# A fused bottleneck block: units of 512 columns across clips in place of 392-column quarters of one clip

## The chip, the cores and the metric

The kernel runs on one core of a Trainium2 chip. The metric is device time in microseconds from launch to end. A profiled execution of the same kernel gives the trace; its span runs from the first to the last instruction.

## The reference

The input `x` is 128 frames of 1024 channels of 14 x 14 pixels in float32, that is 16 clips of T = 8 frames and 196 pixels.

```python
y = einsum('nchw,oc->nohw', x, w1) + b1              # 1024 -> 512 channels
z = y with the 8 frames of a clip as the time axis
out = dw(z, wb1, 1 tap) + dw(z, wb2, 3) + dw(z, wb3, 5) + dw(z, wb4, 7)   # depthwise along time, each + bias
out = einsum('nihw,oi->nohw', out, w2) + b2          # 512 -> 1024 channels
return x + out
```

## The kernel before

**Tiling.** A channel index is (p k): partition p of 128 and k of KB = 8. A unit is a quarter of a clip's pixels (QUARTER = 49) in all 8 frames, so COLS = 392 columns, and there are 64 units. The hidden 512 channels are MB = 4 blocks m.

**Precision.** Each operand is split in a high and a low float32r part (`hi` is the rounded copy, `lo` the difference), and each product is three matmuls: hi*hi, hi*lo, lo*hi. A unit takes 8 x 4 x 3 = 96 matmuls in conv1 (L219 to L221) and 96 in conv2 (L262 to L264), each with its own 128 x 128 weight load.

**Storage.** `clips` holds two whole clips, [P, 2, T, KB, 196]. A clip's load is four DMAs (L149, L169), one for each pair of channel groups, and its store four more (L161); both move runs of 2 x 784 bytes, as the two channel groups of a pair are neighbours in memory. The first clip is loaded in two pieces: 49 pixels of each k (L138, runs of 196 bytes) and the other 147 (L141, runs of 588 bytes); the last clip is stored likewise (L180 in runs of 588 bytes, L185 in runs of 196). Raw weights are staged in the second clip's slot.

**Engines.** SyncE (SP) issues all these DMAs in order. ScalarE makes `x_hi` (L303), copies `y` out of PSUM with its bias (L312) and makes `d_hi` (L323). VectorE makes `x_lo` (L381), runs the taps of the depthwise convolution as one tensor_scalar (L392) and six scalar_tensor_tensor per m (L402; a tap shifts by whole frames, so forms of 343, 294 and 245 columns), makes `d_lo` (L409), and adds x, bias and result in place in `clips` (L417, `add_out`). GpSimd makes `w2_lo` at the start.

**Order.** TensorE runs conv1(u+1) and then conv2(u). Beside conv2(u), VectorE runs the taps of unit u+1 with the eight sums of unit u between them. ScalarE refills `x_hi` for unit u+2 as conv1(u+1) gives its pairs free. `y` has four PSUM banks and `o` four. TensorE waits for `x_lo_ready`, `y_copied`, `d_lo_ready` and `o_read` only. The steady part is a hardware loop on each engine.

Of the kernel before, what the change touches and what calls it, by code (L numbers as in the profile page):

```python
# [5 lines left out]
P = 128  # L21


def bottleneck_kernel(nc, x, w1, w2, small, small_sizes, out):
    f32, f32r = mybir.dt.float32, mybir.dt.float32r
    ALU, ACT = mybir.AluOpType, mybir.ActivationFunctionType
    ds = bass.ds

    T = 8
# [16 lines left out]

    x_v = x.rearrange("(b t) (p k) h w -> b p t k (h w)", t=T, k=KB)
    out_v = out.rearrange("(b t) (p k) h w -> b p t k (h w)", t=T, k=KB)

    ctx = ExitStack()  # L50
    with ctx:
# [6 lines left out]
        clips = sb("clips", [P, 2, T, KB, HW])  # L58
# [9 lines left out]

# [4 lines left out]

# [10 lines left out]
        stage = clips[:, 1, :, :, :].rearrange("p t k s -> p (t k s)")  # L84
        w1_raw = stage[:, 0:C * MB].rearrange("p (k m o) -> p k m o", k=KB, m=MB)
        w2_raw = stage[:, C * MB:2 * C * MB].rearrange("p (j k o) -> p j k o", j=MB, k=KB)
# [8 lines left out]
        x_loaded = [sem(f"x_loaded{j}") for j in range(PAIRS)]  # L95
        first_loaded = [sem(f"first_loaded{k}") for k in range(KB)]
        out_stored = [sem(f"out_stored{j}") for j in range(PAIRS)]
        last_stored = [sem(f"last_stored{j}") for j in range(PAIRS)]
# [18 lines left out]

        last_hi, last_lo = x_hi[:, 0:MB, :], x_lo[:, 0:MB, :]

        def unit_x(v, k0, k1):  # L120

            slot, part = (v // PARTS) % 2, v % PARTS
            if isinstance(v, int):
                a = clips[:, slot, :, k0:k1, part * QUARTER:(part + 1) * QUARTER]
            else:
                a = clips[:, ds(slot, 1), :, k0:k1, ds(part * QUARTER, QUARTER)]
                a = a.rearrange("p o t k s -> p (o t) k s")
            return a.rearrange("p t k s -> p k t s")
# [3 lines left out]
        @block.sync  # L132
        def _(sp):


            for k in range(KB):
                sp.dma_start(w1_raw[:, k, :, :], w1[:, k, :, :]).then_inc(w1_loaded[k], 16)  # L137
                sp.dma_start(clips[:, 0, :, k, 0:QUARTER], x_v[0, :, :, k, 0:QUARTER]).then_inc(first_loaded[k], 16)  # L138
            for j in range(PAIRS):
                for k in (2 * j, 2 * j + 1):  # L140
                    sp.dma_start(clips[:, 0, :, k, QUARTER:HW],  # L141
                                 x_v[0, :, :, k, QUARTER:HW]).then_inc(x_loaded[j], 16)
# [9 lines left out]
            def store(b, j):  # L152

                sp.wait_ge(o_read, KB * (PARTS - 1) + 2 * (j + 1) + KB * PARTS * b)
                if isinstance(b, int):
                    dst, src = out_v[b], clips[:, b % 2, :, 2 * j:2 * j + 2, :]
                    dst = dst[:, :, 2 * j:2 * j + 2, :]
                else:
                    dst = out_v[ds(b, 1), :, :, 2 * j:2 * j + 2, :].rearrange("o p t k s -> (o p) t k s")
                    src = clips[:, ds(b % 2, 1), :, 2 * j:2 * j + 2, :].rearrange("p o t k s -> p (o t) k s")  # L160
                sp.dma_start(dst, src).then_inc(out_stored[j], 16)  # L161

            with sp.Fori(0, CLIPS - 2) as b:
                for j in range(PAIRS):
                    store(b, j)
                for j in range(PAIRS):

                    sp.wait_ge(out_stored[j], 16 * b + 16)
                    sp.dma_start(  # L169
                        clips[:, ds(b % 2, 1), :, 2 * j:2 * j + 2, :].rearrange("p o t k s -> p (o t) k s"),  # L170
                        x_v[ds(b + 2, 1), :, :, 2 * j:2 * j + 2, :].rearrange("o p t k s -> (o p) t k s"),
                    ).then_inc(x_loaded[j], 16)
            for j in range(PAIRS):
                store(CLIPS - 2, j)

            b, rest = CLIPS - 1, HW - QUARTER
            for j in range(PAIRS):
                for k in (2 * j, 2 * j + 1):
                    sp.wait_ge(o_read, KB * (UNITS - 2) + k + 1)
                    sp.dma_start(out_v[b][:, :, k, 0:rest],  # L180
                                 clips[:, b % 2, :, k, 0:rest]).then_inc(out_stored[j], 16)
            for j in range(PAIRS):
                for k in (2 * j, 2 * j + 1):
                    sp.wait_ge(o_read, KB * (UNITS - 1) + k + 1)
                    sp.dma_start(out_v[b][:, :, k, rest:HW],  # L185
                                 clips[:, b % 2, :, k, rest:HW]).then_inc(last_stored[j], 16)
            for j in range(PAIRS):
                sp.wait_ge(out_stored[j], 16 * (CLIPS + 1))
                sp.wait_ge(last_stored[j], 32)
# [3 lines left out]

# [20 lines left out]
        def _(pe):  # L214
            def products1(v, k, m):

# [9 lines left out]
            def conv1(v, first=False):  # L226


                for k in range(KB):
                    if first:  # L230
                        pe.wait_ge(first_lo_ready, 2 * (k + 1))
                    elif k % 2 == 0:
                        pe.wait_ge(x_lo_ready, PAIRS * v + (k // 2 + 1 - PAIRS))
                    for m in range(MB):
                        if k == 0 and not first:
                            pe.wait_ge(y_copied, MB * v + (m + 1 - MB))
                        last = products1(v, k, m)
# [3 lines left out]
            def conv1_last(v):  # L241

                for m in range(MB):
                    pe.wait_ge(y_copied, MB * v + (m + 1 - MB))
                    for k in range(KB):
                        if m == 0 and k % 2 == 0:
                            pe.wait_ge(x_lo_ready, PAIRS * v + (k // 2 + 1 - PAIRS))
                        products1(v, k, m)

            def conv2(v, first=False, d_hi=d_hi, d_lo=d_lo):  # L250

                for k in range(KB):
                    if not first or k >= OB:
                        pe.wait_ge(o_read, KB * v + (k + 1 - OB))
                    o = o_ps[k % OB][:, 0:COLS]
                    for j in range(MB):
                        if first and k == 0:
                            pe.wait_ge(w2_lo_ready, j + 1)
                        if k == 0:
                            pe.wait_ge(d_lo_ready, MB * v + (j + 1))  # L260
# [6 lines left out]
            conv1(0, first=True)  # L267
            conv1(1)
            conv2(0, first=True)
            with pe.Fori(1, UNITS - 2) as u:  # L270
# [7 lines left out]
        def _(act):  # L278
            act.dma_start(params[:, :], small).then_inc(params_loaded, 16)

            def split_first(k):

                act.wait_ge(w1_loaded[k], 16)
                nc.scalar.activation(w1_hi[:, k, :, :], w1_raw[:, k, :, :], ACT.Copy).then_inc(first_hi_ready, 1)
                act.wait_ge(first_loaded[k], 16)
                nc.scalar.activation(x_hi[:, k, :].rearrange("p (t s) -> p t s", t=T),
                                     clips[:, 0, :, k, 0:QUARTER], ACT.Copy).then_inc(first_hi_ready, 1)

            def split_w2(j):

# [3 lines left out]
            def split_x(v, j):  # L294

                act.wait_ge(x_loaded[j], 16 * (v // PARTS) + 32)

                if j < PAIRS - 1:
                    act.wait_ge(x_pair_used, (PAIRS - 1) * v + (j + 1 - (PAIRS - 1)))
                else:  # L300
                    act.wait_ge(y_done, MB * v)
                dst = x_hi[:, 2 * j:2 * j + 2, :].rearrange("p k (t s) -> p k t s", t=T)
                nc.scalar.activation(dst, unit_x(v, 2 * j, 2 * j + 2), ACT.Copy).then_inc(x_hi_ready, 1)  # L303

            def copy_y(v, m, first=False):

                act.wait_ge(y_done, MB * v + (m + 1))
                if not first:
                    act.wait_ge(d_lo_ready, MB * v)
                if first and m == 0:  # L310
# [4 lines left out]
            def split_d(v, m, first=False, hi=d_hi):  # L315

                act.wait_ge(tap_done, NT * MB * v + (NT * (m + 1) if m % 2 else NT * (m + 2) - 1))
                if not first and m == 0:
# [8 lines left out]

            split_x(1, 0)
            split_w2(0)
            for m in range(MB):  # L330
                copy_y(0, m, first=True)
# [4 lines left out]
            split_d(0, 0, first=True)  # L336
            split_d(0, 1, first=True)
            split_x(1, 3)
            split_w2(3)
            split_d(0, 2, first=True)  # L340
            split_d(0, 3, first=True)
            for j in range(PAIRS - 1):
                split_x(2, j)

# [4 lines left out]

            with act.Fori(1, UNITS - 2) as u:  # L350
# [15 lines left out]
        def _(dve):  # L366
            def split_first(k):

# [4 lines left out]
                hi, lo = (a.rearrange("p (t s) -> p t s", t=T) for a in (x_hi[:, k, :].bitcast(f32), x_lo[:, k, :]))  # L373
                nc.vector.tensor_tensor(lo, clips[:, 0, :, k, 0:QUARTER], hi, ALU.subtract).then_inc(first_lo_ready, 1)

            def split_x(v, j):

                dve.wait_ge(x_hi_ready, PAIRS * v + (j + 1 - PAIRS))
                hi = x_hi[:, 2 * j:2 * j + 2, :].bitcast(f32).rearrange("p k (t s) -> p k t s", t=T)
                lo = x_lo[:, 2 * j:2 * j + 2, :].rearrange("p k (t s) -> p k t s", t=T)  # L380
                nc.vector.tensor_tensor(lo, unit_x(v, 2 * j, 2 * j + 2), hi, ALU.subtract).then_inc(x_lo_ready, 1)  # L381

            def depthwise(v, m, sums=lambda n: None):

                before = NT * MB * v
                dve.wait_ge(y_copied, MB * v + (m + 2))
# [6 lines left out]
                for n, tap in enumerate(SIDE_TAPS):  # L395
                    shift = (tap - MID) * QUARTER
# [109 lines left out]
```

## Time and profile before

| | |
|---|---|
| median of 3 runs | 2227.92 us (2226.8 to 2228.0) |
| span of the profiled execution | 2226.7 us |
| time of a run less that span | 1.2 us |
| TensorE busy | 2198.1 us, 12288 matmuls |
| VectorE busy | 1439.3 us |
| ScalarE busy | 481.4 us |
| mean granted TensorE clock | 0.996 |
| moved by DMA | 209.90 MB in 159962 packets |

"Busy" counts time in which at least one instruction of the engine is in flight. Matmuls overlap in the records: one is on record for 0.34 us, while the next starts some 0.18 us after it, so the spacing of starts is what counts. GB in the profile are 10^9 bytes, KB are 1024.

### The profile page before, as it was taken

Reading aid. Unit: us, or ns where it says so; the run is one execution under the profiler, and the core shown is the slowest. Engines: PE = TensorE matmul, PEld = TensorE weight load, DVE = VectorE, ACT = ScalarE, POOL = GpSimd, SP = SyncE. Lnnn points to the kernel's source line nnn. Section 1 sums busy time; section 2 is a strip of 40 time slices with the busy share of each in tenths; the row PEclk is TensorE's granted clock in tenths of the full one; section 3 lists DMA queues with packets and bytes.
Section 4 is the critical chain, followed back from the end, with each engine's and each line's share of the span. In section 5 each row is a group of like instructions: output and inputs, shape, how many; then the busy total and the mean of one; then the engine's idle time right before and its main releaser. Section 6 shows DMA issues by size and latency. Waiting matters only on the chain.

```text
span 2226.7 us, 34860 instructions
## 1 busy us (share of the span) xinstructions
PE 2198.1 (99%) x12288; PEld 2197.1 (99%) x12288; DVE 1439.3 (65%) x2828; ACT 481.4 (22%) x785; POOL 12.9 (1%) x14
## 2 busy tenths in 40 slices
PE   7999999999999999999999999999999999999997
PEld 7999999999999999999999999999999999999997
DVE  6766756657667566576675665766756657667563
ACT  4122221221222212212222122122221221222210
POOL 2000000000000000000000000000000000000000
PEclk9999999999999999999999999999999999999999
DMA  8105060140602406033060320604106051050308
GB/s 255 53 28 203 0 222 9 57 174 0 231 0 81 150 0 231 0 109 122 0 231 0 132 99 0 231 0 162 69 0 231 0 190 40 26 204 0 115 0 116
DMA packets 159962, 209.90 MB, mean 94 GB/s; under 512 B 19152, under 2 KB 158416, under 8 KB 159952
## 3 DMA queue, kind: packets, MB, share of 16 engines
q1 hardware_dynamic: 159808, 209.73, 28.4%
q8 instruction: 6, 0.10, 0.0%
q10 hardware_dynamic: 144, 0.05, 0.0%
q14 instruction: 4, 0.03, 0.0%
HBM read 107.00 MB, written 102.76 MB: 94 GB/s over the span
## 4 chain that ended last, share of the span: by engine, by line
PE 97%; DVE 1%; SPq 1%; DMA 0%; issue 0%; ACT 0%
PE o_ps L264 16%; PE o_ps L263 16%; PE o_ps L262 16%; PE y_ps L220 16%; PE y_ps L219 16%; PE y_ps L221 16%; DVE yd L402 1%; DMA clips<-x_dram 0%; SPq L137 0%; SPq L141 0%; SPq L138 0%; DVE x_lo L381 0%; DVE yd L392 0%; SPq L144 0%; DVE d_lo L409 0%
## 5 line engine op out<-in xcount | busy, mean ns | idle before, releaser
L402 DVE SCALAR_TENSOR_TENSOR yd<-yd,params 128x343 f32<-128x343 f32 (+2 forms) x1536 | 716.6, 522 | 0.0
L219 PE MATMUL y_ps<-x_hi,w_hi 128*128 128x392 f32 x2048 | 699.2, 341 | 13.5 <-DVE x_lo L381 7.5
L220 PE MATMUL y_ps<-x_lo,w_hi 128*128 128x392 f32 x2048 | 699.4, 342 | 0.0
L221 PE MATMUL y_ps<-x_hi,w_lo 128*128 128x392 f32 x2048 | 696.4, 340 | 0.0
L264 PE MATMUL o_ps<-d_hi,w_lo 128*128 128x392 f32 x2016 | 688.5, 342 | 0.0
L263 PE MATMUL o_ps<-d_lo,w_hi 128*128 128x392 f32 x2016 | 686.4, 340 | 0.0
L262 PE MATMUL o_ps<-d_hi,w_hi 128*128 128x392 f32 x2016 | 685.5, 340 | 0.0
L381 DVE TENSOR_TENSOR x_lo<-clips,x_hi 128x784 fp32r<-128x784 f32 x252 | 245.0, 973 | 553.8 <-ACT x_hi L303 553.7
L219 PEld LDWEIGHTS y_ps<-x_hi,w_hi 128*128 128x128 f32 x2048 | 385.6, 188 | 14.2 <-DVE x_lo L381 8.1
L220 PEld LDWEIGHTS y_ps<-x_lo,w_hi 128*128 128x128 f32 x2048 | 385.8, 188 | 0.0
L221 PEld LDWEIGHTS y_ps<-x_hi,w_lo 128*128 128x128 f32 x2048 | 385.8, 188 | 0.0
L417 DVE SCALAR_TENSOR_TENSOR clips<-o_ps,params,clips 128x392 f32 (+1 forms) x512 | 318.2, 621 | 96.0 <-PE o_ps L264 96.0
L263 PEld LDWEIGHTS o_ps<-d_lo,w_hi 128*128 128x128 f32 x2016 | 380.2, 189 | 0.0
L262 PEld LDWEIGHTS o_ps<-d_hi,w_hi 128*128 128x128 f32 x2016 | 378.8, 188 | 0.0
L264 PEld LDWEIGHTS o_ps<-d_hi,w_lo 128*128 128x128 f32 x2016 | 377.9, 187 | 0.0
L303 ACT ACTIVATE x_hi<-clips 128x784 fp32r (+1 forms) x252 | 217.6, 864 | 584.0 <-PE y_ps L221 575.7
L323 ACT ACTIVATE d_hi<-yd 128x392 fp32r<-128x392 f32 x252 | 113.4, 521 | 989.9 <-PE o_ps L264 978.1
L392 DVE TENSOR_SCALAR yd<-yd,params,bias 128x392 f32<-128x392 f32 x256 | 112.1, 481 | 111.2 <-ACT yd L312 111.2
L312 ACT ACTIVATE yd<-y_ps,params 128x392 f32<-128x392 f32 x256 | 140.5, 588 | 115.9 <-PE y_ps L221 115.8
L409 DVE TENSOR_TENSOR d_lo<-yd,d_hi 128x392 fp32r<-128x392 f32 x252 | 125.3, 558 | 0.4 <-ACT d_hi L323 0.4
L262 PE MATMUL o_ps<-x_hi,w_hi 128*128 128x392 f32 x32 | 10.9, 341 | 0.0
L263 PE MATMUL o_ps<-x_lo,w_hi 128*128 128x392 f32 x32 | 10.9, 339 | 0.0
(21 smaller groups left out, 70.8 us busy)
## 6 DMA issues: line engine op xcount, KB each, us to landing
clips<-x_dram SPq DMA_DIRECT2D x60, 1568.0 KB, 15.0
out_dram<-clips SPq DMA_DIRECT2D x60, 1568.0 KB, 6.3
clips<-x_dram SPq DMA_DIRECT2D x8, 588.0 KB, 7.9
out_dram<-clips SPq DMA_DIRECT2D x8, 588.0 KB, 7.9
clips<-w_dram SPq DMA_DIRECT2D x8, 256.0 KB, 4.6
clips<-w_dram SPq DMA_DIRECT2D x4, 512.0 KB, 8.1
clips<-x_dram SPq DMA_DIRECT2D x8, 196.0 KB, 4.3
out_dram<-clips SPq DMA_DIRECT2D x8, 196.0 KB, 11.3
```

What stands on the lines that cost most here:

```text
L219: nc.tensor.matmul(y, hi, x_hi[:, k, :], start=(k == 0), stop=False)
L220: nc.tensor.matmul(y, hi, x_lo[:, k, :], start=False, stop=False)
L221: last = nc.tensor.matmul(y, lo, x_hi[:, k, :], start=False, stop=(k == KB - 1))
L262: nc.tensor.matmul(o, hi, d_hi[:, j, :], start=(j == 0), stop=False)
L263: nc.tensor.matmul(o, hi, d_lo[:, j, :], start=False, stop=False)
L264: last = nc.tensor.matmul(o, lo, d_hi[:, j, :], start=False, stop=(j == MB - 1))
L303: nc.scalar.activation(dst, unit_x(v, 2 * j, 2 * j + 2), ACT.Copy).then_inc(x_hi_ready, 1)
L312: nc.scalar.activation(yd[:, m, :], y_ps[m][:, 0:COLS], ACT.Identity, bias=b1_t[:, m:m + 1]).then_inc(y_copied, 1)
L381: nc.vector.tensor_tensor(lo, unit_x(v, 2 * j, 2 * j + 2), hi, ALU.subtract).then_inc(x_lo_ready, 1)
L402: nc.vector.scalar_tensor_tensor(d, yd[:, i, of], taps[:, i, tap:tap + 1], d, ALU.mult, ALU.add).then_inc(tap_done, 1)
L409: nc.vector.tensor_tensor(lo[:, m, :], yd[:, D_AT[m], :], hi[:, m, :].bitcast(f32), ALU.subtract).then_inc(d_lo_ready, 1)
L417: nc.vector.scalar_tensor_tensor(xs, o, b2_t[:, k:k + 1], xs, ALU.add, ALU.add).then_inc(o_read, 1)
```

## The change

A unit is now 64 neighbouring pixels (SPAN) of the 16 x 196 = 3136 pixels of all clips laid end to end: 49 units of 8 x 64 = 512 columns. A unit may lie across the border of two clips; `pieces(u)` gives the one or two stretches. `xs` holds x by unit in a ring of four slots. A load or a store is one DMA for each k and piece, with runs of at most 256 bytes. The loops are unrolled. The order of the work on TensorE, ScalarE and VectorE stays, with the 49 units in place of 64.

```diff
-    PARTS = 4
-    QUARTER = HW // PARTS
-    COLS = T * QUARTER
-    UNITS = CLIPS * PARTS
+    SPAN = 64
+    COLS = T * SPAN
+    UNITS = CLIPS * HW // SPAN
+    RING = 4
+    def pieces(u):
+        found, at, end = [], u * SPAN, (u + 1) * SPAN
+        while at < end:
+            n = min(end - at, HW - at % HW)
+            found.append((at // HW, at % HW, n, at - u * SPAN))
+            at += n
+        return found
+    def moved(u):
+        return sum(2 * len(pieces(v)) for v in range(u % RING, u + 1, RING))
-        clips = sb("clips", [P, 2, T, KB, HW])
+        xs = sb("xs", [P, RING, KB, T, SPAN])
+        raw1 = xs[:, RING - 2, :, :, :].rearrange("p k t s -> p (k t s)")
+        raw2 = xs[:, RING - 1, :, :, :].rearrange("p k t s -> p (k t s)")
+        def unit_x(u, k0, k1):
+            return xs[:, u % RING, k0:k1, :, :].rearrange("p k t s -> p k (t s)")
...
+            def load(u, k, signal):
+                for b, s, n, to in pieces(u):
+                    sp.dma_start(xs[:, u % RING, k, :, to:to + n],
+                                 x_v[b, :, :, k, s:s + n]).then_inc(signal, 16)
+            def load_pair(u, j):
+                for k in (2 * j, 2 * j + 1):
+                    load(u, k, x_loaded[u % RING][j])
+            def store(u, j):
+                for k in (2 * j, 2 * j + 1):
+                    sp.wait_ge(o_read, KB * u + k + 1)
+                    for b, s, n, of in pieces(u):
+                        sp.dma_start(out_v[b, :, :, k, s:s + n],
+                                     xs[:, u % RING, k, :, of:of + n]).then_inc(out_stored[u % RING][j], 16)
...
             sp.wait_ge(first_lo_ready, 2 * KB)
+            for j in range(PAIRS):
+                load_pair(2, j)
             sp.wait_ge(w2_lo_ready, MB)
             for j in range(PAIRS):
-                sp.dma_start(clips[:, 1, :, 2 * j:2 * j + 2, :],
-                             x_v[1, :, :, 2 * j:2 * j + 2, :]).then_inc(x_loaded[j], 16)
+                load_pair(3, j)
+            for u in range(UNITS):
+                for j in range(PAIRS):
+                    store(u, j)
+                if u + RING < UNITS:
+                    for j in range(PAIRS):
+                        sp.wait_ge(out_stored[u % RING][j], 16 * moved(u))
+                        load_pair(u + RING, j)
...
-            with pe.Fori(1, UNITS - 2) as u:
+            for u in range(UNITS - 2):
                 conv1(u + 1)
                 conv2(u)
```

## Rows read from the trace of the kernel before

**Rows 1.** The page: span, busy engines, packets.
```profile
span 2226.7 us, 34860 instructions
...
PE 2198.1 (99%) x12288; PEld 2197.1 (99%) x12288; DVE 1439.3 (65%) x2828; ACT 481.4 (22%) x785; POOL 12.9 (1%) x14
...
DMA packets 159962, 209.90 MB, mean 94 GB/s; under 512 B 19152, under 2 KB 158416, under 8 KB 159952
```

**Rows 2.** The page: the chain that ended last, by engine.
```profile
PE 97%; DVE 1%; SPq 1%; DMA 0%; issue 0%; ACT 0%
```

**Rows 3.** Stretches of TensorE: its busy us (records), clock, DMA share, GB/s.
```profile
100.00:2100.00 2000.00, 2000.00 (x11211) 1.00 0.26 93
46.00:52.00 6.00, 5.81 (x18) 0.52 1.01 353
300.00:335.00 35.00, 35.00 (x198) 1.00 1.02 362
```

**Rows 4.** Timeline of TensorE at 6 us: start, us, instruction, idle before it.
```profile
6.05 0.70 PE L219 MATMUL y_ps<-x_hi,w_hi 128*128 128x392 f32 x1 [6.05 <-DVE x_lo L374]
6.55 0.53 PE L220 MATMUL y_ps<-x_lo,w_hi 128*128 128x392 f32 x1
6.88 0.53 PE L221 MATMUL y_ps<-x_hi,w_lo 128*128 128x392 f32 x1
```

**Rows 5.** Timeline of TensorE and its weight loads at 36.5 us.
```profile
36.52 0.19 PEld L219 LDWEIGHTS y_ps<-x_hi,w_hi 128*128 128x128 f32 x1 [2.65 <-DVE x_lo L381]
36.52 0.45 PE L219 MATMUL y_ps<-x_hi,w_hi 128*128 128x392 f32 x1 [2.33 <-DVE x_lo L381]
36.63 0.19 PEld L220 LDWEIGHTS y_ps<-x_lo,w_hi 128*128 128x128 f32 x1
36.80 0.33 PE L220 MATMUL y_ps<-x_lo,w_hi 128*128 128x392 f32 x1
```

**Rows 6.** The page, costliest groups: one of weight loads.
```profile
L262 PEld LDWEIGHTS o_ps<-d_hi,w_hi 128*128 128x128 f32 x2016 | 378.8, 188 | 0.0
```

**Rows 7.** Waits of TensorE: us in total, times, longest.
```profile
PE y_ps L219 <- DVE x_lo L381: 7.5, 2, 5.2
```

**Rows 8.** Timeline of VectorE beside conv2 of one unit.
```profile
501.78 1.93 DVE L402 SCALAR_TENSOR_TENSOR yd<-yd,params 128x343 f32<-128x343 f32 x4
503.62 0.62 DVE L417 SCALAR_TENSOR_TENSOR clips<-o_ps,params,clips 128x392 f32 x1
...
515.63 0.85 DVE L402 SCALAR_TENSOR_TENSOR yd<-yd,params 128x245 f32<-128x245 f32 x2
516.39 0.62 DVE L417 SCALAR_TENSOR_TENSOR clips<-o_ps,params,clips 128x392 f32 x1
516.93 1.99 DVE L409 TENSOR_TENSOR d_lo<-yd,d_hi 128x392 fp32r<-128x392 f32 x4
```

**Rows 9.** Stretches, conv1 and conv2: PE, PEld, DVE, ACT, POOL, clock, DMA.
```profile
498.40:515.50 17.10, 17.10 (x98) 17.10 (x97) 15.79 (x34) 1.64 (x3) 0.00 (x0) 1.00 0.00 0
481.30:498.40 17.10, 17.10 (x98) 17.10 (x97) 6.44 (x12) 5.72 (x10) 0.00 (x0) 1.00 0.00 0
```

**Rows 10.** The same columns (the last is GB/s) for two stretches of final stores.
```profile
2185.00:2200.00 15.00, 15.00 (x86) 15.00 (x85) 7.33 (x15) 0.95 (x2) 0.00 (x0) 1.00 1.14 223
2205.00:2220.00 15.00, 6.65 (x38) 6.32 (x36) 2.50 (x4) 0.00 (x0) 0.00 (x0) 0.86 1.44 90
```

**Rows 11.** The same columns for two stretches of the first loads.
```profile
16.00:36.00 20.00, 18.19 (x102) 17.87 (x101) 10.82 (x16) 9.16 (x13) 5.18 (x3) 1.00 1.13 325
5.00:15.00 10.00, 8.95 (x38) 8.95 (x39) 7.02 (x12) 6.84 (x12) 1.84 (x4) 1.00 1.13 269
```

**Rows 12.** Timeline of the end: last store issues, matmul and sum.
```profile
2208.72 9.28 SPq L185 DMA_DIRECT2D out_dram<-clips  x4
2211.31 0.34 PE L264 MATMUL o_ps<-x_hi,w_lo 128*128 128x392 f32 x1
2211.68 0.63 DVE L417 SCALAR_TENSOR_TENSOR clips<-o_ps,params,clips 128x392 f32<-128x392 f32 x1 [1.51 <-PE o_ps L264]
```

More of the change, by code:

```diff
@@ L94, in bottleneck_kernel @@
         params_loaded = sem("params_loaded")
[L95 removed]
         first_loaded = [sem(f"first_loaded{k}") for k in range(KB)]
[L97 to L98 removed]
+        x_loaded = [[sem(f"x_loaded{r}_{j}") for j in range(PAIRS)] for r in range(RING)]
+        out_stored = [[sem(f"out_stored{r}_{j}") for j in range(PAIRS)] for r in range(RING)]
         pool_step = sem("pool_step")
@@ L173, in _ @@
[L173 to L186, printed above, removed]
@@ L187, in _ @@
-            for j in range(PAIRS):
-                sp.wait_ge(out_stored[j], 16 * (CLIPS + 1))
-                sp.wait_ge(last_stored[j], 32)
+                load_pair(3, j)
+            for u in range(UNITS):
+                for j in range(PAIRS):
+                    store(u, j)
[3 more added lines that the diff above has]
+                        load_pair(u + RING, j)
+            for u in range(UNITS - RING, UNITS):
+                for j in range(PAIRS):
+                    sp.wait_ge(out_stored[u % RING][j], 16 * moved(u))
@@ L224, in products1, with conv1 @@
                 return last
-            def conv1(v, first=False):
+            def conv1(v):
                 for k in range(KB):
-                    if first:
+                    if v == 0:
                         pe.wait_ge(first_lo_ready, 2 * (k + 1))
                     elif k % 2 == 0:
-                        pe.wait_ge(x_lo_ready, PAIRS * v + (k // 2 + 1 - PAIRS))
+                        pe.wait_ge(x_lo_ready, PAIRS * (v - 1) + k // 2 + 1)
                     for m in range(MB):
-                        if k == 0 and not first:
-                            pe.wait_ge(y_copied, MB * v + (m + 1 - MB))
+                        if k == 0 and v > 0:
+                            pe.wait_ge(y_copied, MB * (v - 1) + m + 1)
                         last = products1(v, k, m)
@@ L243, in conv1_last, with conv2 @@
                 for m in range(MB):
-                    pe.wait_ge(y_copied, MB * v + (m + 1 - MB))
+                    pe.wait_ge(y_copied, MB * (v - 1) + m + 1)
                     for k in range(KB):
                         if m == 0 and k % 2 == 0:
-                            pe.wait_ge(x_lo_ready, PAIRS * v + (k // 2 + 1 - PAIRS))
+                            pe.wait_ge(x_lo_ready, PAIRS * (v - 1) + k // 2 + 1)
                         products1(v, k, m)
-            def conv2(v, first=False, d_hi=d_hi, d_lo=d_lo):
+            def conv2(v, d_hi=d_hi, d_lo=d_lo):
                 for k in range(KB):
-                    if not first or k >= OB:
-                        pe.wait_ge(o_read, KB * v + (k + 1 - OB))
+                    if KB * v + k >= OB:
+                        pe.wait_ge(o_read, KB * v + k + 1 - OB)
                     o = o_ps[k % OB][:, 0:COLS]
                     for j in range(MB):
-                        if first and k == 0:
+                        if v == 0 and k == 0:
                             pe.wait_ge(w2_lo_ready, j + 1)
                         if k == 0:
-                            pe.wait_ge(d_lo_ready, MB * v + (j + 1))
+                            pe.wait_ge(d_lo_ready, MB * v + j + 1)
                         hi, lo = w2_hi[:, j, k, :], w2_lo[:, j, k, :]
@@ L265, in conv2 @@
                     last.then_inc(o_done, 1)
-            conv1(0, first=True)
-            conv1(1)
-            conv2(0, first=True)
-            with pe.Fori(1, UNITS - 2) as u:
+            conv1(0)
+            for u in range(UNITS - 2):
                 conv1(u + 1)
@@ L294, in split_x, with copy_y @@
             def split_x(v, j):
-                act.wait_ge(x_loaded[j], 16 * (v // PARTS) + 32)
+                before = 2 * len(pieces(0)) if v % RING == 0 else 0
+                act.wait_ge(x_loaded[v % RING][j], 16 * (moved(v) - before))
                 if j < PAIRS - 1:
-                    act.wait_ge(x_pair_used, (PAIRS - 1) * v + (j + 1 - (PAIRS - 1)))
+                    if v > 1 or j >= 0:
+                        act.wait_ge(x_pair_used, (PAIRS - 1) * (v - 1) + j + 1)
                 else:
                     act.wait_ge(y_done, MB * v)
[L302 to L308, printed above, removed]
+                nc.scalar.activation(x_hi[:, 2 * j:2 * j + 2, :], unit_x(v, 2 * j, 2 * j + 2),
+                                     ACT.Copy).then_inc(x_hi_ready, 1)
+            def copy_y(v, m):
+                act.wait_ge(y_done, MB * v + m + 1)
+                if v > 0:
                     act.wait_ge(d_lo_ready, MB * v)
-                if first and m == 0:
+                elif m == 0:
                     act.wait_ge(params_loaded, 16)
@@ L313, in copy_y, with split_d @@
                                      bias=b1_t[:, m:m + 1]).then_inc(y_copied, 1)
-            def split_d(v, m, first=False, hi=d_hi):
+            def split_d(v, m, hi=d_hi):
                 act.wait_ge(tap_done, NT * MB * v + (NT * (m + 1) if m % 2 else NT * (m + 2) - 1))
-                if not first and m == 0:
+                if v > 0 and m == 0:
                     if hi is d_hi:
@@ L330, in _ @@
             for m in range(MB):
-                copy_y(0, m, first=True)
+                copy_y(0, m)
             split_x(1, 1)
@@ L335, in _ @@
             split_w2(2)
-            split_d(0, 0, first=True)
-            split_d(0, 1, first=True)
+            split_d(0, 0)
+            split_d(0, 1)
             split_x(1, 3)
             split_w2(3)
-            split_d(0, 2, first=True)
-            split_d(0, 3, first=True)
+            split_d(0, 2)
+            split_d(0, 3)
             for j in range(PAIRS - 1):
@@ L347, in _ @@
             split_x(2, PAIRS - 1)
-            with act.Fori(1, UNITS - 2) as u:
+            for u in range(1, UNITS - 2):
                 for m in range(MB):
@@ L372, in split_first @@
                 dve.wait_ge(first_hi_ready, 2 * k + 2)
-                hi, lo = (a.rearrange("p (t s) -> p t s", t=T) for a in (x_hi[:, k, :].bitcast(f32), x_lo[:, k, :]))
-                nc.vector.tensor_tensor(lo, clips[:, 0, :, k, 0:QUARTER], hi, ALU.subtract).then_inc(first_lo_ready, 1)
+                nc.vector.tensor_tensor(x_lo[:, k, :], unit_x(0, k, k + 1)[:, 0, :], x_hi[:, k, :].bitcast(f32),
+                                        ALU.subtract).then_inc(first_lo_ready, 1)
             def split_x(v, j):
[L378 to L381, printed above, removed]
+                dve.wait_ge(x_hi_ready, PAIRS * (v - 1) + j + 1)
+                nc.vector.tensor_tensor(x_lo[:, 2 * j:2 * j + 2, :], unit_x(v, 2 * j, 2 * j + 2),
+                                        x_hi[:, 2 * j:2 * j + 2, :].bitcast(f32), ALU.subtract).then_inc(x_lo_ready, 1)
             def depthwise(v, m, sums=lambda n: None):
                 before = NT * MB * v
-                dve.wait_ge(y_copied, MB * v + (m + 2))
+                dve.wait_ge(y_copied, MB * v + m + 2)
                 if m > 0:
@@ L395, in depthwise @@
                 for n, tap in enumerate(SIDE_TAPS):
-                    shift = (tap - MID) * QUARTER
+                    shift = (tap - MID) * SPAN
                     to = slice(max(0, -shift), COLS - max(0, shift))
@@ L446, in _ @@
             beside_conv2(0)
-            with dve.Fori(1, UNITS - 2) as u:
+            for u in range(1, UNITS - 2):
                 for m in range(MB):
```

53 lines of the change are left out of this document (12 added, 41 removed).

## The prediction, made before the change was timed

> **What bounds the kernel now.** I read the page first. TensorE is busy for 2198.1 us of a span of 2226.7 us, VectorE for 1439.3 [rows 1], and the chain that ended last is TensorE for 97% [rows 2]. So the time is a stream of matmuls with a little lead, some holes and a tail, and what counts is the spacing of their starts. Over 2000 us it is 2000 / 11211 = 0.1784 us [rows 3]. The DMA engines don't touch it: the 35 us with a DMA share of 1.02 hold 198 records, 0.177 us each [rows 3]. The waits of TensorE inside the stream are 7.5 us, all in unit 1, for `x_lo` [rows 7].
>
> The stretch of half clock gives the second thing to see. There the starts lie 0.33 us apart [rows 4], which is 392 columns at 1.2 GHz (0.3267) and nothing more. At 2.4 GHz 392 columns are 0.1633 us, and the spacing is 15.1 ns longer. Something costs 15.1 ns a matmul at the full clock, or the columns themselves come more slowly than the clock.
>
> The sum of before: first matmul at 6.05 [rows 4]; 12287 spacings of 0.1784 are 2192.0; holes 7.5; the last matmul starts at 2211.31 [rows 12], so 5.8 is left over, and that is the half clock (18 records in the 5.81 us busy at a clock of 0.52 [rows 3], about as many at the start). The tail from 2211.31 to 2226.7 is 15.4. A run is 1.2 above the span (2227.92 against 2226.7).
>
> **The stream.** 64 x 192 = 12288 matmuls of 392 columns become 49 x 192 = 9408 of 512. The columns are the same, 4,816,896; only what is paid per matmul can fall. 512 columns at 2.4 GHz are 0.2133 us. The unknown is what becomes of the 15.1 ns. Three readings:
> (a) It is fixed per pair of weight load and matmul: 0.2284 us, and 9408 of them are 2149.0.
> (b) It goes with the columns (392 columns in 0.1784 is 0.4552 ns each): 0.2331 us, 2192.6.
> (c) It is the weight load showing: a load is on record for 188 ns [rows 6], more than the 163 ns of a matmul's columns, and would hide wholly behind 213.3 ns: 2007.0.
> For (c) speaks how near 188 is to 178. Against it speaks the pair after the idle at 36.5 us: the second weight load starts 0.11 us after the first, so the loader is free again after 0.11 us, yet the second matmul starts 0.28 us after the first [rows 5], that is 0.11 for the load and 0.17 for the matmul's columns, nearly the full spacing without a load ahead to wait for. Against (b) speaks nothing but that DMA traffic on the same memory leaves the spacing alone [rows 3]. I take (a).
>
> The row says 15.1 ns of overhead at the full clock and none at the half clock. The Trainium skill (TensorE: Matmul & The Clock Gate, "Wait — 56ns, not 53.3ns?") has the same shape: N columns divided by 1.2 GHz when cold, and N divided by 2.4 GHz plus about 2.5 ns, the same at 128 and at 512 columns, when warm. Taken at its figure, the spacing would be 215.8 ns and the stream, an estimate from that page, 2030; this trace disagrees with the size at 392 columns (15.1), and no run here has shown 512.
>
> **Holes and half clock.** In unit 1 TensorE waits for `x_lo` of the later pairs, which VectorE makes between the taps of unit 0. Less must be loaded before them (unit 1 alone and not the rest of clip 0: 2.1 MB for 4.8), the matmuls of pairs 0 and 1 last longer (48 x 0.2284 = 11.0 for 8.6), and VectorE's taps grow less than that: a tap of 343 columns takes 0.46 us (four from 501.78 to 503.62) and one of 245 takes 0.38 (two from 515.63 to 516.39) [rows 8], so 0.8 ns for each more column, and 448 columns are 0.55, by 1.2 where the matmul grows by 1.28. I take 3 us of holes (bounds 0 and 7.5 x 1.3 = 9.8) and 2.5 of half clock, that of the start alone.
>
> **Lead and tail.** The first x load grows from 196 to 256 KB: first matmul at 6.2. At the end, four stores of 196 KB are still being issued from 2208.72 to 2218.00 [rows 12], one in 2.3 us, behind the large stores of three quarters of a clip. After the change no such block is left; a store of one k has 1024 packets, 64 for each of 16 DMA engines, 2.3 us at the price below, and TensorE gives a k every 12 x 0.2284 = 2.7. So it keeps up, and the tail is the last matmul, the sum, one store and its landing: I take 8 (bounds 5 and 15.4).
>
> **VectorE.** Beside conv2 it is busy 15.79 of 17.1 us [rows 9]. The longest it could become is by columns, 15.79 x 1.306 = 20.6, beside a conv2 of 96 x 0.2284 = 21.9. The sum, 0.54 us now [rows 8], is at most 0.70, and is one in 2.7. In conv1 it is busy 6.44 of 17.1, so what is late is caught up there. Cost nothing; without that cover it would be VectorE's excess times 48. ScalarE has 1.64 and 5.72 of 17.1 [rows 9]. The wait for `y_copied` keeps its place. The unrolled code takes no waiting away: no hole between iterations is among the waits.
>
> **The transfers.** This is what the change adds. 34 units are one piece and 15 are two (each of the 15 borders between clips falls within a unit), so 64 pieces by 128 partitions, 8 frames and 8 channel groups: 524,288 packets in each direction for 159,962 in all now [rows 1], of 256 bytes or less. Prices for each of 16 engines: a store packet of 196 bytes is 196 x 16 / 90 = 34.8 ns, one of 588 bytes 588 x 16 / 223 = 42.2 [rows 10]. A load of 196 bytes: in the first stretch a weight DMA of 256 KB and an x DMA of 196 KB go in turn at 269 GB/s, 1.72 us a pair, 27.5 engine-us; less 128 weight packets at 101 ns (2048 x 16 / 325) that is 14.3 ns; 588 bytes are 29 (588 x 16 / 325) [rows 11]. On the line between, 256 bytes are 35.9 and 16.6, and I take 35.5 and 16 for the mixture. 524,288 x 51.5 / 16 = 1688 us of a stream of 2149, 79%: hidden. The break-even is 2149 x 16 / 524,288 = 65.6 ns a pair.
>
> In time: unit u is stored in conv2(u), and unit u+4 then loaded into its slot. ScalarE wants it 5.5 us into the second block after, 49 us after the end of conv2(u). A unit of two pieces stores 16,384 packets in 36 us, from 3 us into conv2 to 17 us after it, and the load behind is 8 more: 25 of 49. In SP's queue the load stands ahead of store(u+1), which starts 22 us later at the earliest. Zero cost; if the cover is gone, the DMA time itself is the kernel's.
>
> **Sum.** 6.2 + 2149.0 + 3 + 2.5 + 8 = 2168.7, and 1.2: 2170 us, 2.6% less. With (a) and the bounds of the rest, 2163 to 2190.
>
> **The rivals.**
> 1. DMA becomes the bound: slower. Between single packets of loads and stores mixed in one queue nothing has been timed; at the price of the 588-byte ones (42.2 + 29 = 71.2 ns, a bound from above by the nearest rows) the transfers take 2333 us, and with lead and tail about 2353. It decides from 65.6 ns on; slower than before from about 67.5. For it: the share of 1.44 in the final stores with only 90 GB/s [rows 10]; and stretches of a few bytes at the borders. Against it: sums at the measured prices leave a fifth free. Chance 0.12.
> The Trainium skill (DMA: Bandwidth & Descriptors, "Specifications") says that below 512 bytes a transfer is a read-modify-write and off line rate; the trace agrees as to stores of 196 bytes (90 GB/s for 223), and every packet of the new kernel is on that side.
> 2. The overhead hides (c): 2007.0 + 20.9 = 2028; what lies between it and (a), with part of the load showing (spacing up to 0.222, 2109), counts here. Chance 0.16. The page's 215.8 ns lies in it: 2051.
> 3. The change does not save on the stream, since the loss goes with the columns (b): 2192.6 + 20.9 = 2213.5, 0.6% less by holes and tail alone. Chance 0.10.
> My own case: 0.62.
>
> **How the numbers follow.** 2170 is the likeliest case. The range leaves out rival 1 (0.12) and the lower half of rival 2 (0.08): from a spacing of 0.2183 (2054 + 21 = 2075) to the upper end of rival 3, 2216. About 0.2%, 4.5 us, can be told from no change. Faster: my case, rival 2, nearly all of rival 3: 0.86. Slower: nearly all of rival 1: 0.11. Same: the rest, 0.03.
>
> **What would show it.** Matmul records in 2000 us of the middle: 8757 by (a), 8580 by (b), 9377 by (c). TensorE's waits for `x_lo` in unit 1 of about 3 us and none later; a first idle for `x_lo` in the middle, with ScalarE waiting for a DMA of `xs` before it, would be rival 1, and it would come every third unit first. The DMA share should be some 0.8 throughout, with about 1.07 million packets. The last issue of a store should end within 2 us of the last sum. I am wrong if the spacing at 512 columns is not 392's plus 50 ns, or if packets of both directions cost more than 65 ns a pair.

## The result and the profile after

The changed kernel takes 2153.73 us (median of 4 runs, 2153.44 to 2154.01) against 2227.36 before: a ratio of 0.9669, 95% interval 0.9656 to 0.9683, 3.3% less. The forecast was 2170 us, with a range of 2075 to 2216. Below, a kernel for which no ratio is given ran once.

The page, the middle of TensorE (busy us, records, clock, DMA share, GB/s) and its waits, after:

```profile
span 2152.1 us, 23257 instructions
...
PE 2137.3 (99%) x9408; PEld 1768.4 (82%) x9408; DVE 1349.7 (63%) x2168; ACT 454.1 (21%) x605; POOL 12.1 (1%) x14
...
DMA packets 1066939, 211.31 MB, mean 98 GB/s; under 512 B 1065296, under 2 KB 1065296, under 8 KB 1066832
...
q1 hardware_dynamic: 1066688, 209.78, 66.9%
...
PE 98%; DVE 1%; ACT 0%; DMA 0%; issue 0%; SPq 0%; ACTq 0%
```
```profile
100.00:2100.00 2000.00, 2000.00 (x8825) 1.00 0.67 95
```
```profile
PE y_ps L189 <- DVE x_lo L329: 6.8, 1, 6.8
PE y_ps L189 <- DVE x_lo L334: 4.2, 2, 2.8
```

TensorE is still the chain that ended last, 98% for 97% [rows 2]. The spacing is 2000 / 8825 = 0.2266 us where it was 0.1784 [rows 3]: 13.3 ns above 512 columns at 2.4 GHz. The weight loads, on record for 188 ns each as before, cover 82% of the span and no longer 99%. The DMA engines have 6.7 times the packets at a share of 66.9%, and no wait of TensorE comes from them. The waits after the first matmul are 4.2 us, in unit 1 as before [rows 7]. They are two, and behind the first of them the matmuls are spaced 0.43 us for a while, which is 512 columns at 1.2 GHz; from 46.0 to 48.8 us the granted clock is 0.50:

```profile
44.81 0.50 PE L189 MATMUL y_ps<-x_hi,w_hi 128*128 128x512 f32 x1 [2.83 <-DVE x_lo L334]
...
45.88 0.63 PE L190 MATMUL y_ps<-x_lo,w_hi 128*128 128x512 f32 x1
46.31 0.63 PE L191 MATMUL y_ps<-x_hi,w_lo 128*128 128x512 f32 x1
```

The end, after (start, us, instruction):

```profile
2147.88 0.39 PE L230 MATMUL o_ps<-x_hi,w_lo 128*128 128x512 f32 x1
2148.30 0.75 DVE L365 SCALAR_TENSOR_TENSOR xs<-o_ps,params,xs 128x512 f32<-128x512 f32 x1 [1.97 <-PE o_ps L230]
2149.08 0.37 SPq L134 DMA_DIRECT2D out_dram<-xs  x1
```

The last store is issued at once after the last sum, in 0.37 us, where four of them stood behind one another for 9.28 us [rows 12]. The tail is 2152.1 - 2147.88 = 4.2 us, where it was 15.4.

Span by parts, forecast and measured: first matmul 6.2 and 6.75; stream 2149.0 and 2131.9 (9407 x 0.2266); holes 3 and 4.2; half clock and what is left over 2.5 and 5.0; tail 8 and 4.2; a run above its span 1.2 and 1.9.

Against the kernel before, the span fell by 74.6 us. The stream gives 60.1 of them (2192.0 to 2131.9), the tail 11.2, the holes 3.3. Of the 60.1, about 43 are the 2880 matmuls that are gone, at 15.1 ns each, and about 17 come from the other 9408, which pay 13.3 ns and no longer 15.1.

### The profile page after: what moved, and what is told of

Read it like the earlier page. It is cut to its first block, busy times and chain, and to the rows that moved or that the text cites. A ratio compares the mean times of both kernels' runs of the same rounds, so it can differ in the third digit from the quotient of the medians.

```text
span 2152.1 us, 23257 instructions
## 1 busy us (share of the span) xinstructions
PE 2137.3 (99%) x9408; PEld 1768.4 (82%) x9408; DVE 1349.7 (63%) x2168; ACT 454.1 (21%) x605; POOL 12.1 (1%) x14
## 2 busy tenths in 40 slices
DMA packets 1066939, 211.31 MB, mean 98 GB/s; under 512 B 1065296, under 2 KB 1065296, under 8 KB 1066832
## 3 DMA queue, kind: packets, MB, share of 16 engines
q1 hardware_dynamic: 1066688, 209.78, 66.9%
## 4 chain that ended last, share of the span: by engine, by line
PE 98%; DVE 1%; ACT 0%; DMA 0%; issue 0%; SPq 0%; ACTq 0%
PE o_ps L229 17%; PE o_ps L230 17%; PE o_ps L228 17%; PE y_ps L189 16%; PE y_ps L190 16%; PE y_ps L191 16%; DVE yd L353 0%; DVE yd L343 0%; DMA xs<-x_dram 0%; DVE x_lo L334 0%; ACT yd L273 0%; DVE d_lo L359 0%; ACT x_hi L264 0%; DVE xs L365 0%; DVE x_lo L329 0%
## 5 line engine op out<-in xcount | busy, mean ns | idle before, releaser
L353 DVE SCALAR_TENSOR_TENSOR yd<-yd,params 128x448 f32<-128x448 f32 (+2 forms) x1176 | 654.8, 611 | 0.0
L189 PE MATMUL y_ps<-x_hi,w_hi 128*128 128x512 f32 x1568 | 611.9, 390 | 11.0 <-DVE x_lo L329 6.8
L190 PE MATMUL y_ps<-x_lo,w_hi 128*128 128x512 f32 x1568 | 611.7, 390 | 0.0
L191 PE MATMUL y_ps<-x_hi,w_lo 128*128 128x512 f32 x1568 | 611.4, 390 | 0.0
L228 PE MATMUL o_ps<-d_hi,w_hi 128*128 128x512 f32 x1536 | 597.5, 389 | 0.0
L229 PE MATMUL o_ps<-d_lo,w_hi 128*128 128x512 f32 x1536 | 597.5, 389 | 0.0
L230 PE MATMUL o_ps<-d_hi,w_lo 128*128 128x512 f32 x1536 | 597.5, 389 | 0.0
L334 DVE TENSOR_TENSOR x_lo<-xs,x_hi 128x1024 fp32r<-128x1024 f32 x192 | 234.6, 1223 | 548.0 <-ACT x_hi L264 548.0
L365 DVE SCALAR_TENSOR_TENSOR xs<-o_ps,params,xs 128x512 f32<-128x512 f32 x392 | 291.9, 745 | 118.3 <-PE o_ps L230 118.3
L264 ACT ACTIVATE x_hi<-xs 128x1024 fp32r<-128x1024 f32 x192 | 202.9, 1058 | 552.4 <-PE y_ps L191 550.9
```

The source lines that it names most:

```text
L189: nc.tensor.matmul(y, hi, x_hi[:, k, :], start=(k == 0), stop=False)
L190: nc.tensor.matmul(y, hi, x_lo[:, k, :], start=False, stop=False)
L191: last = nc.tensor.matmul(y, lo, x_hi[:, k, :], start=False, stop=(k == KB - 1))
L228: nc.tensor.matmul(o, hi, d_hi[:, j, :], start=(j == 0), stop=False)
L229: nc.tensor.matmul(o, hi, d_lo[:, j, :], start=False, stop=False)
L230: last = nc.tensor.matmul(o, lo, d_hi[:, j, :], start=False, stop=(j == MB - 1))
```

## The experiments

**Everything but the columns.** The rest of the change with units of 392 columns.

```diff
-    SPAN = 64
...
-    RING = 4
+    SPAN = 49
...
+    RING = 5
```

> The changed kernel with SPAN 49 in place of 64: 64 units of 392 columns, runs of 196 bytes, a ring of five slots (the raw weights don't fit in two smaller ones), loops unrolled. If the gain is the number of matmuls alone, with a fixed cost for each, the spacing is 0.1784 us as before, the stream 12287 x 0.1784 = 2192 us, and with lead, holes, half clock and tail as in the changed kernel (some 19 us) the span is 2211, 0.993 of before. Rival: the ring (x contiguous for each unit) or the unrolled loops make a matmul cheaper too; then the spacing is 0.1767 (392 columns and the 13.3 ns that the changed kernel shows), the stream 2171 and the span 2190, 0.984 of before.

Measured: 2230.47 us against 2230.4 of before beside it, ratio 1.000 (0.9991 to 1.0009). The span, the packets of SyncE's queue, and TensorE's middle and end:

```profile
span 2229.8 us, 30039 instructions
...
q1 hardware_dynamic: 1066688, 209.78, 118.8%
```
```profile
100.00:2100.00 2000.00, 2000.00 (x11210) 1.00 1.22 95
...
2206.09 13.30 SPq L133 DMA_DIRECT2D out_dram<-xs  x5
2207.66 0.34 PE L230 MATMUL o_ps<-x_hi,w_lo 128*128 128x392 f32 x1
```

The spacing is 0.1784, so neither the ring nor the unrolled loops make a matmul cheaper: the rival falls, and what the stream gained comes with the 512 columns. The 0.7% that I gave to start and tail didn't come. The last matmul starts 3.6 us earlier than before (2207.66 for 2211.31), but the tail is 22.1 us: the last stores of 196-byte runs stand in a queue (share 1.22 in the middle). So this run doesn't test the 11.2 us that the changed kernel gained in its tail; there the queue was free.

**Each matmul cut in two**, conv1 in 256 + 256 and conv2 in 384 + 128 columns.

```diff
+            def mm(o, w, x, cut, start, stop):
+                nc.tensor.matmul(o[:, 0:cut], w, x[:, 0:cut], start=start, stop=False)
+                return nc.tensor.matmul(o[:, cut:COLS], w, x[:, cut:COLS], start=False, stop=stop)
```

> The changed kernel with each matmul of 512 columns cut in two, conv1 in 256 and 256, conv2 in 384 and 128 columns, each with its own weight load. If 13.3 ns are paid for every matmul whatever its width, 256 columns are spaced 0.120 us, 384 columns 0.173 and 128 columns 0.067, and the stream is 18816 x 0.120 = 2258 us, the span near 2280. Rival: the weight load is a floor under narrow matmuls; if that floor is the 0.178 us of the kernel before, 256 columns are spaced 0.178 and the stream is 18816 x 0.178 = 3349 us. A floor of 0.11 us (the time after which the loader was free again in the kernel before) would leave 256 columns at 0.120 and bring 128 columns to 0.11.

Measured: a span of 2495.8 us. Timelines of TensorE in conv1 and in conv2:

```profile
1000.22 0.28 PE L187 MATMUL y_ps<-x_hi,w_lo 128*128 128x256 f32 x1
1000.34 0.28 PE L188 MATMUL y_ps<-x_hi,w_lo 128*128 128x256 f32 x1
...
1021.86 0.39 PE L187 MATMUL o_ps<-d_hi,w_lo 128*128 128x384 f32 x1
1022.09 0.22 PE L188 MATMUL o_ps<-d_hi,w_lo 128*128 128x128 f32 x1
1022.15 0.39 PE L187 MATMUL o_ps<-d_hi,w_hi 128*128 128x384 f32 x1
```

256 columns are spaced 0.120 us, 106.7 + 13.3 ns, far below 0.178. So the weight load was no floor under 392 columns, and reading (c) falls. A pair of 384 and 128 takes 0.287 us (six of them, from 1021.86 on, take 1.72), 0.047 more than 0.173 + 0.067. How it splits is not shown: by the records the next start comes 0.23 behind the wide matmul and 0.06 behind the short one. If the wide one has its 0.173, the short one costs 0.113, as a floor of 0.11 us would have it, which is what the pair after the idle had shown [rows 5]. By that estimate the floor binds only below about 240 columns (0.113 x 2400 - 32, as 13.3 ns are 32 columns).

**conv1 in bfloat16.** The operands of conv1 are less exact here.

```diff
-        w1_hi = sb("w1_hi", [P, KB, MB, P], f32r)
...
-        x_hi = sb("x_hi", [P, KB, COLS], f32r)
...
+        w1_hi = sb("w1_hi", [P, KB, MB, P], bf16)
...
+        x_hi = sb("x_hi", [P, KB, COLS], bf16)
```

`w1_lo` and `x_lo` are changed likewise; conv2 of the last unit, which used `x_hi` and `x_lo` before, gets two float32r buffers of its own.

> The changed kernel with the operands of conv1 (w1 and x, high and low parts) in bfloat16 in place of float32r, so less exact; conv2 stays float32r. If the 13.3 ns belong to the pair of weight load and matmul as such, conv1 is spaced 0.2267 us as conv2 and the span stays 2152. Rival: they belong to float32r operands; then conv1 falls toward 0.2133 (the Trainium skill, TensorE: Matmul & The Clock Gate, has 215.7 ns for 512 columns in bfloat16), by 4704 x 0.011 = 52 us, and the span is about 2100.

Measured: a span of 2103.4 us, 48.7 less. Timeline of TensorE in conv2 and in conv1:

```profile
1000.22 0.39 PE L229 MATMUL o_ps<-d_hi,w_hi 128*128 128x512 f32 x1
...
1000.90 0.39 PE L229 MATMUL o_ps<-d_hi,w_hi 128*128 128x512 f32 x1
...
1015.13 0.38 PE L190 MATMUL y_ps<-x_hi,w_hi 128*128 128x512 bf16 x1
...
1016.42 0.38 PE L190 MATMUL y_ps<-x_hi,w_hi 128*128 128x512 bf16 x1
```

Six matmuls from 1015.13 to 1016.42: 0.215 each, while conv2 stays at 0.2267 (three from 1000.22 to 1000.90). All but 1.7 of the 13.3 ns go with the float32r operands. Which operand pays is not shown: weights and x were changed together, and a weight load is on record for 98 ns in bfloat16 and for 188 in float32r. The spacing alone would give 4704 x 0.0117 = 55 us, 6 more than the span lost; where these went wasn't traced.

The Trainium skill (TensorE: Matmul & The Clock Gate, "Wait — 56ns, not 53.3ns?") has 215.7 ns for 512 columns, and the 0.215 here agrees for bfloat16. For this kernel's float32r matmuls it is not the figure, so the 215.8 in the prediction was no estimate for them.

**448 columns**, by `SPAN = 56` and a ring of five.

> The changed kernel with SPAN 56: 56 units of 448 columns, runs of at most 224 bytes, a ring of five slots. A fixed 13.3 ns gives a spacing of 0.2000 us and a stream of 10752 x 0.2000 = 2150 us, span 2170; the 15.1 ns of 392 columns would give 0.2018, 2169 and 2189. DMA: with runs of 196 bytes the queue's packets took 118.8% of the engines' span and with 256 bytes 66.9%, at the same number of packets. If the size of a run sets that, 224 bytes lie between, near 93%. If it is the start of the runs on 4 bytes and not on 16, 224-byte runs (they start on 16) are near 67%.

Measured: 2243.38 us, where before took 2229.36 beside it: 0.6% slower, in one run. The span is 2241.6 us. The middle of TensorE and the queue:

```profile
100.00:2100.00 2000.00, 2000.00 (x9679) 1.00 0.64 93
```
```profile
q1 hardware_dynamic: 1066688, 209.78, 63.7%
```

Neither case: the spacing is 0.2066, 20.0 ns above the columns. The overhead is not one fixed figure: 13.3 ns at 256 and 512 columns, 15.1 at 392, 20.0 at 448. The DMA share answers the second question, below.

**Does the extra hang on addresses?** The correction products are cut to 448 columns in conv1 and 392 in conv2, in the buffers of 512; the last columns are less exact.

```diff
-                nc.tensor.matmul(y, hi, x_lo[:, k, :], start=False, stop=False)
+                nc.tensor.matmul(y[:, 0:448], hi, x_lo[:, k, 0:448], start=False, stop=False)
...
```

> The changed kernel with the two correction products (hi x lo, lo x hi) cut short, 448 of 512 columns in conv1 and 392 in conv2, so the last columns are less exact; the buffers and their pitch of 2048 bytes stay. If the extra over columns / 2.4 GHz (13.3 ns at 512, 20.0 at 448, 15.1 at 392) hangs on the number of columns, the spacing after a matmul of 448 columns is 0.2067 and of 392 about 0.178. If it hangs on where the rows of x_hi and d_hi begin in memory (all on 2048 bytes here, on 1792 and 1568 there), they are 0.2000 and 0.1767.

Measured: a span of 1945.5 us. Timeline of TensorE in conv1, and its middle:

```profile
999.78 0.39 PE L189 MATMUL y_ps<-x_hi,w_hi 128*128 128x512 f32 x1
1000.01 0.37 PE L190 MATMUL y_ps<-x_lo,w_hi 128*128 128x448 f32 x1
1000.21 0.37 PE L191 MATMUL y_ps<-x_hi,w_lo 128*128 128x448 f32 x1
1000.42 0.39 PE L189 MATMUL y_ps<-x_hi,w_hi 128*128 128x512 f32 x1
```
```profile
100.00:1900.00 1800.00, 1800.00 (x8806) 1.00 0.77 106
```

Three matmuls of conv1 take 0.64 us (999.78 to 1000.42): 0.2267 + 2 x 0.2067 by the number of columns, 0.627 by the addresses. Over 1800 us and both convolutions, the number of columns would give 8827 matmuls and the addresses 8950; there were 8806. So it is the number of columns. Why 448 of them cost more than 392 or 512 stays open.

**DMA: cut the runs of the stores, then those of the loads,** in both cases into at most 32 pixels.

```diff
+    def halves(u):
+        return [(b, s + d, min(32, n - d), at + d) for b, s, n, at in pieces(u) for d in range(0, n, 32)]
...
-                    for b, s, n, of in pieces(u):
+                    for b, s, n, of in halves(u):
```

> The changed kernel with every store cut into runs of at most 32 pixels: 917504 store packets in place of 524288, loads as they are. At the prices of the prediction (34.8 ns a store packet, 16 a load packet, for each of 16 engines) the transfers take (917504 x 34.8 + 524288 x 16) / 16 = 2520 us, more than the stream, and the span is about 2540 with SyncE and ScalarE waiting for DMA. Rival: a store packet is cheaper in the steady state; from the DMA share of 0.669 of the changed kernel a pair is 43.9 ns, so with 16 for the load 27.9 for the store, the transfers take 2124 us, just under the stream, and the span stays at 2152 or rises by a few us.

> The changed kernel with every load, not the stores, cut into runs of at most 32 pixels: 917504 load packets for 524288. With 16 ns for each extra load packet the engines have 393216 x 16 / 16 = 393 us more work, some 1830 to 1900 us in all, still under the stream of 2132: span 2152, unchanged. Rival: a load packet costs as much as a store packet; then it is as the run with cut stores, 2288 us, with ScalarE waiting for DMA.

Cut stores: 2290.41 us, span 2288.5. The queue, and the longest waits on DMA and on it in turn:

```profile
q1 hardware_dynamic: 1466048, 209.81, 135.8%
```
```profile
ACT x_hi L266 <- DMA xs<-x_dram: 702.2, 109, 29.1
...
PE o_ps L230 <- DVE xs L367: 65.9, 10, 11.8
```

Cut loads: span 2151.9, no change. The queue:

```profile
q1 hardware_dynamic: 1466048, 209.81, 71.2%
```

Rival 1 thus exists, and it looks like this: ScalarE waits for x, VectorE behind it comes late with its sums, and TensorE waits for a bank. It needed 917,504 store packets. Of the 136.4 us that the span grew, 65.9 are these waits of TensorE; 22.6 are matmuls at the lower clock behind them (it is busy 2159.9 us for 2137.3, at a mean granted clock of 0.973 for 0.999); and 48.0 are the tail, as the last matmul starts at 2236.28 and stores are still being issued until 2282.7.

The same number of load packets costs no time, and the share rises by 4.3 points, 3.8 ns for each added packet where 16 were expected. SyncE issues as many DMAs here as with cut stores, so it is not the issuing that costs the 136 us.

If the 16 engines worked for the whole span, that is 2288.5 x 16 = 36,616 engine-us; at 14 ns for a load packet, 524,288 loads are 7340, and a store packet is at most 32 ns. It is an estimate, near the 34.8 of the final stores [rows 10]. This run lies between its two cases (2540 and 2152).

**Where the runs begin.** Each unit starts 33 pixels later, the last one wraps to the first clip.

```diff
-            n = min(end - at, HW - at % HW)
-            found.append((at // HW, at % HW, n, at - u * SPAN))
+            p = (at + 33) % (CLIPS * HW)
+            n = min(end - at, HW - p % HW)
+            found.append((p // HW, p % HW, n, at - u * SPAN))
```

> The changed kernel with every unit's 64 pixels begun 33 pixels later (the last unit wraps to the first clip): the same count and sizes of runs within 2%, but the long runs begin on 4 bytes in HBM and no longer on 16. If the start of a run sets its price (runs of 196 bytes, which begin on 4, took 118.8% of the engines' span, runs of 224 bytes, on 16, took 63.7%), the share rises from 67% to above 110, and the time by the backlog at the end alone, some 10 to 20 us. If the size sets it, the share stays between 65 and 76% and the time at 2152 to 2156.

Measured: 2174.62 us, ratio to before 0.977 (0.9752 to 0.9788). The queue, then a stretch near the end (PE, PEld, DVE, ACT, POOL, clock, DMA share, GB/s) and the last matmul:

```profile
q1 hardware_dynamic: 1083328, 209.78, 95.8%
```
```profile
2120.00:2140.00 20.00, 20.00 (x90) 16.58 (x89) 6.21 (x9) 0.00 (x0) 0.00 (x0) 1.00 1.52 81
...
2149.81 0.39 PE L231 MATMUL o_ps<-x_hi,w_lo 128*128 128x512 f32 x1
```

By alignment alone, 1.6% more packets aside, the share goes from 66.9 to 95.8% (less than the 110 expected) and the kernel loses 21 us. Some 20 of them are the tail: 2149.81 to 2174.4 is 24.6 us of queue, for 4.2. Runs of 224 bytes that begin on multiples of 16 took 63.7%, and runs of 196 bytes, which begin on multiples of 4, took 118.8%; what the smaller size and the mixed starts each add to the 95.8 is not parted. So the change took a load off DMA that I hadn't counted: its pieces of 64 pixels begin on multiples of 16 bytes.

**The holes at the start.** Three orders of the first unit's work. First x of unit 1 ahead of all else:

```diff
-            split_x(1, 0)
+            for j in range(PAIRS - 1):
+                split_x(1, j)
             split_w2(0)
             for m in range(MB):
                 copy_y(0, m)
...
```

> The changed kernel with the work of unit 1's x ahead at the start: x of unit 1 loaded ahead of w2, its pairs 0 to 2 split ahead of unit 0's copies and taps, pair 3 in the first taps. If the two holes of TensorE (2.8 and 1.4 us) and the half clock behind the second (7 matmuls at 0.2 us more) are VectorE's order alone, they go and the span is 2146 us, 0.997 of the changed kernel's. Rival: the taps of unit 0 end later and the hole moves to conv2 of unit 0, which waits for d_lo: no change, 2152.

Measured: 2153.12 us, ratio to before 0.9654 (0.9641 to 0.9667), span 2151.3: no difference from the changed kernel (0.9656 to 0.9683) can be told. Waits of TensorE, then VectorE and GpSimd:

```profile
PE o_ps L228 <- DVE d_lo L355: 2.9, 1, 2.9
PE y_ps L189 <- ACT yd L273: 0.7, 1, 0.7
```
```profile
33.60 11.04 DVE L349 SCALAR_TENSOR_TENSOR yd<-yd,params 128x448 f32<-128x448 f32 x8
34.75 7.88 POOL L181 TENSOR_TENSOR w_lo<-xs,w_hi 128x1024 fp32r<-128x1024 f32 x3 [1.82 <-ACT w_hi L253]
```

The rival was right: the hole moved to conv2. But the rows show why: eight taps take 11.04 us, 1.38 each, while GpSimd makes w2_lo (7.88 us from 34.75 on). In the changed kernel, eight take 4.58 without it, and what GpSimd slows there is the two operations ahead of them, which take 5.17 us beside it and 1.00 elsewhere:

```profile
33.81 5.03 POOL L181 TENSOR_TENSOR w_lo<-xs,w_hi 128x1024 fp32r<-128x1024 f32 x2 [8.08 <-ACT w_hi L253]
...
33.96 5.17 DVE L343 TENSOR_SCALAR yd<-yd,params,bias 128x512 f32<-128x512 f32 x2
39.05 4.58 DVE L353 SCALAR_TENSOR_TENSOR yd<-yd,params 128x448 f32<-128x448 f32 x8
```

The half clock stands behind the hole of 2.83 us, which is the first of the two in time, and not behind the second as the expectation has it. Second, then, w2_lo on VectorE:

> The changed kernel with w2_lo made on VectorE, between the splits of unit 1's x, and none of it on GpSimd; copies of unit 0 ahead of the last part of w2. In the run with the new order alone the first eight taps took 11.0 us beside GpSimd's subtractions, 1.38 us each, and 0.57 without them. If the holes of the start come from that slowing, the taps fall to 0.57, both holes (4.2 us in the changed kernel) and the half clock behind them (7 to 9 matmuls, 0.2 us more each) go, and the span is 2146 us, 0.997 of the changed kernel's. Rival: VectorE's own work between y of unit 0 and conv2 of unit 0 is too long; a hole of about 3 us stays ahead of conv2.

Measured: 2149.21 us, 0.9639 (0.9626 to 0.9652), span 2147.4; the eight taps took 4.58 us, and one hole was left, behind ScalarE's copies:

```profile
33.86 4.58 DVE L344 SCALAR_TENSOR_TENSOR yd<-yd,params 128x448 f32<-128x448 f32 x8
...
PE y_ps L185 <- ACT yd L269: 2.1, 1, 2.1
```

Third:

> The version with w2_lo on VectorE, with the copies of unit 0's y ahead of the third part of w2 on ScalarE, which had held them 2.1 us, and the last two parts of w2_lo between the taps. If that hold was the one hole left, it goes and the span falls from 2147.4 to 2145 us. Rival: the same work then comes later on VectorE and the hole moves to conv2 of unit 0: 2147 again.

Measured: 2146.58 us, 0.9645 (0.9632 to 0.9658), span 2144.8. After the first matmul TensorE has no wait for another engine:

```profile
PE y_ps L185 <- DVE x_lo L322: 6.3, 1, 6.3
```

By the spans that is 7.3 us below the changed kernel. Of these, 4.2 are the two holes and about 1.7 the half clock behind the first; the rest is mostly an earlier first matmul (6.35 for 6.75) and fewer matmuls at half clock at the start, which the new order doesn't explain. By ratios the second version just beats the changed kernel (0.9652 against 0.9656 where the intervals come nearest), and the third's interval (to 0.9658) just meets the changed kernel's. Which of the two is faster is not shown; either gains about 0.3%, and for the third that is not clear of the noise.

## Why the prediction was right, and where it was off

**The stream** was the step that decided, and the mechanism of (a) held in kind: each pair of weight load and matmul pays something besides its columns, and 2880 pairs are gone at equal columns. There were 8825 matmuls in 2000 us, where (a) has 8757, (b) 8580 and (c) 9377. Cutting the matmuls shows (c) wrong by itself.

Its size was off: the extra is 13.3 ns at 512 columns and not the 15.1 of 392, so the term is 17.1 us too high. By the sign that the prediction gave for itself, the spacing of 392 columns plus 50 ns, this was a miss: it is 48.2 ns more. And "fixed" was the wrong word: at 448 columns the extra is 20.0, and the same change with 448 columns ran 0.6% slower than before. Nothing in the prediction tells 448 from 512, so it was luck that the chosen width is one with a small extra.

The span was missed by 16.6 us (2168.7 against 2152.1), about as much as the stream alone. That is luck too: the tail was 3.8 too high, and lead, holes and half clock were 4.3 too low together.

**Lead**: 6.75 for 6.2.

**Holes**: 4.2 for 3, in unit 1 as said. I put them down to VectorE's work and missed that GpSimd all but stops it meanwhile (4.2 us in two operations).

**Half clock** and what the sum leaves over: 5.0 for 2.5. The start took about 2.4, as said, read from the spacing of 0.43 us alone, as the clock column stands at 1.00 there, before [rows 11] and after. Some 1.7 came behind the hole of 2.83 us, where TensorE falls to half clock again, which I hadn't counted. The rest I can't place.

**Tail**: 4.2 for 8. The reason (the store keeps up with TensorE) held, and the price of a last store was too high. The last issue ended 0.4 us after the last sum, within the 2 us that were given.

**VectorE, ScalarE, SP's order**: no cost, and no wait of TensorE in the middle.

**Transfers**: 1,066,939 packets as forecast, hidden as forecast, at a share of 0.67 for the 0.8 forecast. By the queue's share, a pair took 0.669 x 16 x 2152.1 / 524,288 = 43.9 ns for 51.5. The share counts packets that overlap: it stood at 1.22 in the middle with 392 columns, and TensorE waited for none. So 43.9 is a bound from above, and a share near 1 is not yet the break-even of 65.6 ns. The step failed in one way that did no harm: I drew a line over the size of a run between packets of 196 and 588 bytes, and left out where a run begins in memory. With the size kept, that alone moved the share from 66.9 to 95.8%, while 224 bytes in place of 256 left it at 63.7. Rival 1, at 0.12, was a real mechanism, with store packets as its price.

Two slips in the sums moved nothing: 12288 x 0.1784 makes (b) 2192.2 and not 2192.6, and the bounds of the parts add up to about 2184 at the upper end and not to 2190. And of the starts at 6 us, only the second and third lie 0.33 apart; the first and second lie 0.50 apart [rows 4].

## What to carry to other kernels

Where TensorE bounds a kernel in float32r, count weight-load and matmul pairs, and take the overhead from a run at the very width: it was 13.3, 20.0 and 15.1 ns at 512, 448 and 392 columns. Before runs are shortened for it, sum the store packets and look where they begin; here, runs that begin on 4 bytes in place of 16 cost 21 us, and stores cut in two 137. A helper on GpSimd beside VectorE's critical work may cost more than doing that work on VectorE.

## What the runs showed that was not expected

- Spacing above columns / 2.4 GHz in float32r: 13.3 ns at 256 and 512 columns, 20.0 at 448, 15.1 at 392, and the same within 2 ns where the rows of the operand are 2048 bytes apart; about 2 in bfloat16 at 512. Matmuls of 384 and 128 columns in turn take 0.047 us a pair more than that, which a floor of about 0.113 us under the short one would explain.
- Queue share of a million packets: 66.9% on 16 bytes, 95.8% when shifted to 4, 118.8% for 196-byte runs on 4. A share above 100% in the middle held up nothing but the last stores; 135.8% held up TensorE.
- 393,216 more load packets: no change. As many more store packets: 137 us.
- A two-input operation on GpSimd stretched eight taps of VectorE from 4.58 to 11.04 us, and two operations with one tensor input from 1.00 to 5.17.
